# Attention outputs of each head turned by crossbar DMA transposes instead of TensorE transposes

### What does this kernel compute?

```python
def reference(x, w_dq, w_uq, w_dkv, w_ukv, w_out, w_gate, w_up, w_down):
    xn = _layernorm(x)                       # x: 2 x 4096 x 2048
    q = heads(xn @ w_dq.T @ w_uq.T)          # 16 heads of 128
    k, v = split_heads(xn @ w_dkv.T @ w_ukv.T)
    attn = softmax(causal(q @ k.T / sqrt(128)))
    out = join_heads(attn @ v)               # tokens x (16 * 128)
    attention = out @ w_out.T
    # ternary weights, activations rounded to 8 bits per token
    ffn = bitlinear(silu(bitlinear(xn, w_gate)) * bitlinear(xn, w_up), w_down)
    return x + attention + ffn
```

### What was edited?

The item "o" is gone from the fill lists (and with it the transposes on TensorE and the copies on VectorE). SP issues one `dma_start_transpose` per head from onrm to otall, between its weight loads: for heads 0 to 12 after the load of block 10, 15, 21 and so on (`TURN_AT`), for head 13 behind the last of these loads, for head 14 ahead of gate tile 1, for head 15 after gate and up tile 2. The next normalise waits for the transfer of the head before; the first `gate_first` and the out-projection wait for all 16. The remaining items are spread over 28 half slots of a head in place of 30.

```diff
@@ -47,15 +47,13 @@
 
 def items_of(h):
     fl = [f for j in range(4, 8) for f in (("k", h, j), ("v", h, j))]
-    if h >= 1:
-        fl = fl[:3] + [("o", h - 1, 0)] + fl[3:]
     if h == HN - 1:
-        return fl[:5] + [("s", h, 0)] + fl[5:6] + [("s", h, 1)] + fl[6:]
+        return fl[:4] + [("s", h, 0)] + fl[4:5] + [("s", h, 1)] + fl[5:]
     return fl + [f for j in range(4) for f in (("k", h + 1, j), ("v", h + 1, j))]
 
 
 FIRST_ITEMS = [f for j in range(4) for f in (("k", 0, j), ("v", 0, j))]
-ALL_ITEMS = FIRST_ITEMS + [f for h in range(HN) for f in items_of(h)] + [("o", HN - 1, 0)]
+ALL_ITEMS = FIRST_ITEMS + [f for h in range(HN) for f in items_of(h)]
 ITEM_NO = {f: i + 1 for i, f in enumerate(ALL_ITEMS)}
 NITEM = len(ALL_ITEMS)
 LAST_FILL = ITEM_NO["v", HN - 1, 7]
@@ -71,7 +69,8 @@
 EVAC_AT = [j + (1 if j < 8 else 2 if j < 12 else 3) for j in range(NKC)]
 OWN_AT = [1 + 3 * it // 2 for it in range(8)]
 
-FILL_AT = {1 + k * 35 // 30: (2 + k // 2, 2 * (k % 2)) for k in range(30)}
+TURN_AT = [(11 * h + 1) // 2 + 4 for h in range(1, HN - 2)]
+FILL_AT = {1 + k * 35 // 28: (2 + k // 2, 2 * (k % 2)) for k in range(28)}
 
 H_SLOT = [4 + p if p < 4 else (p + 2) % 4 if p < 22 else p % 2 for p in range(FH // 2 - 2)]
 H_USE = [1 + H_SLOT[:p].count(s) for p, s in enumerate(H_SLOT)]
@@ -189,7 +188,6 @@
     pp = tuple(nc.alloc_psum_tensor("pp%d" % i, [128, 1024], F32) for i in range(4))
     banks = tuple(pp[i // 2][:, 512 * (i % 2):512 * (i % 2) + 512] for i in range(8))
 
-    obank = pp[1].ap().bitcast(BF16)[:, 1024:2048]
     tbanks = tuple(pp[2 + i // 2].ap().bitcast(BF16)[:, 1024 * (i % 2):1024 * (i % 2) + 1024] for i in range(4))
 
     stack = contextlib.ExitStack()
@@ -206,7 +204,7 @@
     tp_mm, tp_v, dkv_mm, dkv_s = sem("tp_mm"), sem("tp_v"), sem("dkv_mm"), sem("dkv_s")
     xo_ld, xqn_s, xqm_v, xq_sc, xqr_s, xq_v = ((sem("xo_ld0"), sem("xo_ld1")), sem("xqn_s"), sem("xqm_v"),
                                                sem("xq_sc"), sem("xqr_s"), sem("xq_v"))
-    xt_mm, xt_v, xqs_o = sem("xt_mm"), sem("xt_v"), (sem("xqs_o0"), sem("xqs_o1"))
+    xt_mm, xt_v, xqs_o, ot_o = sem("xt_mm"), sem("xt_v"), (sem("xqs_o0"), sem("xqs_o1")), sem("ot_o")
     qp_mm, qp_ev = sem("qp_mm"), sem("qp_ev")
     p_in, p_u = tuple(sem("p_in%d" % i) for i in range(3)), sem("p_u")
     v_in, p_v = tuple(sem("v_in%d" % i) for i in range(V_RING)), sem("p_v")
@@ -328,6 +326,11 @@
                 e.wait_ge(ut_s, n - 2)
             e.dma_start(out=ust[:, n % 2, :], in_=wu_d[n]).then_inc(uw_in[n % 2], 16)
 
+        def turn_out(h):
+            e.wait_ge(nr_v, 3 * (h + 1))
+            e.dma_start_transpose(out=otall[:, h, :].rearrange("p (u c) -> p u c", c=128),
+                                  in_=onrm.ap().rearrange("p u c -> p (u c)")).then_inc(ot_o, 16)
+
         for b in range(NV):
             if b == NV - 6:
                 e.wait_ge(kv_ev, ITEM_NO["v", 11, 7])
@@ -336,17 +339,24 @@
             if b >= V_RING:
                 e.wait_ge(p_v, 2 * (b - V_RING + 1))
             e.dma_start(out=svr[:, b % V_RING, :], in_=scale_blocks[V_FIRST + b]).then_inc(v_in[b % V_RING], 16)
+            if b in TURN_AT:
+                turn_out(TURN_AT.index(b))
+        for h in range(len(TURN_AT), HN - 2):
+            turn_out(h)
         e.wait_ge(p_v, 2 * NV)
         e.wait_ge(xqs_o[0], 64)
         e.wait_ge(xqs_o[1], 64)
         e.dma_start(out=xqfm.ap().rearrange("p t f c -> p t (f c)"), in_=xqs_d.rearrange("t p c -> p t c")
                     ).then_inc(xqf_in, 16)
+        turn_out(HN - 2)
         load_gate(1)
         e.wait_ge(kv_ev, LAST_FILL)
         load_up(1)
         for n in range(2, FH):
             load_gate(n)
             load_up(n)
+            if n == 2:
+                turn_out(HN - 1)
 
         def load_h(p):
             if p in (0, 1):
@@ -729,9 +739,6 @@
             elif kind == "v":
                 e.tensor_copy(out=vg[:, i % 2, 4 * j:4 * j + 4, 0:128],
                               in_=banks[bank_no].rearrange("p (j c) -> p j c", c=128)).then_inc(kv_ev, 1)
-            elif kind == "o":
-                e.tensor_copy(out=otall[:, i, :], in_=obank if bank_no == 3 else tbanks[bank_no - 4]
-                              ).then_inc(kv_ev, 1)
             elif j == 0:
                 e.tensor_copy(out=auxs[0:1, 4:6], in_=banks[bank_no][0:1, 0:2]).then_inc(kv_ev, 1)
             else:
@@ -748,7 +755,7 @@
             if 0 in groups:
                 e.wait_ge(pv_mm, NT * (h + 1))
                 if h >= 1:
-                    e.wait_ge(kv_mm, ITEM_NO["o", h - 1, 0])
+                    e.wait_ge(ot_o, 16 * h)
                     e.wait_ge(nr_v, 3 * h)
                 for g in range(3):
                     e.reciprocal(out=cols[g].unsqueeze(2), in_=sums_out[g][:, :, 128:129]).then_inc(rc_v, 1)
@@ -804,6 +811,8 @@
         def gate_first(n):
             e.wait_ge(m2, n + 1)
             e.wait_ge(s1_s, n + 1)
+            if n == 0:
+                e.wait_ge(ot_o, 16 * HN)
             if n >= 2:
                 e.wait_ge(hm_v, n - 1)
             e.tensor_tensor(out=gs[:, n % 2, 0:512], in0=banks[n % 2], in1=p1s[:, n % 2, :], op=ALU.add
@@ -940,7 +949,6 @@
         token_sum(4)
         s1_sum(0)
         s4_sum(0)
-        item_evac(("o", HN - 1, 0), 3)
         clip_gate(1)
         clip_up(1)
         for st in range(FH + 1):
@@ -1188,13 +1196,7 @@
 
         def fill_mm(f, bank_no, lo, hi):
             kind, i, j = f
-            if kind == "o":
-                if lo == 0:
-                    e.wait_ge(nr_v, 3 * (i + 1))
-                out = obank if bank_no == 3 else tbanks[bank_no - 4]
-                for u in range(2 * lo, 2 * hi):
-                    mm = e.transpose(out=out[:, 128 * u:128 * u + 128], in_=onrm[:, u, :], identity=identb[:])
-            elif kind == "s":
+            if kind == "s":
                 if hi < 4:
                     return
                 if j == 0:
@@ -1269,7 +1271,7 @@
             mm.then_inc(pv_mm, 1)
 
         def scale_rows():
-            e.wait_ge(kv_ev, NITEM - 1)
+            e.wait_ge(kv_ev, NITEM)
             e.wait_ge(sg_v, 8)
             for half in range(2):
                 e.matmul(out=banks[6 + half], lhsT=onesf[:],
@@ -1330,6 +1332,8 @@
             product(6 + n % 2, ws[:, 1, :, :], tsum[:, 1, :, :, :], False, m6)
 
         def prod2(n):
+            if n == 0:
+                e.wait_ge(nr_v, 3 * HN)
             if n >= 2:
                 e.wait_ge(c11_v, n - 1)
             product(n % 2, gate_w(n, 1), own(0, 1), True, m2)
@@ -1357,7 +1361,6 @@
                 prod6(n)
                 prod2(n)
             else:
-                fill_mm(("o", HN - 1, 0), 3, 0, 4)
                 prod2(n)
                 prod6(n)
             prod4(n)
@@ -1377,7 +1380,7 @@
             out_half(oc, 0)
             out_half(oc, 1)
 
-        e.wait_ge(kv_ev, NITEM)
+        e.wait_ge(ot_o, 16 * HN)
         e.wait_ge(wo_in[0], 16)
         out_half(0, 0)
         prod3(FH - 1)
```

### What did one profiled run look like?

How to read it: one execution, slowest core, us unless ns; L and a number is a source line. 1 busy time by engine, 2 the same in 40 slices (tenths; PEclk the granted TensorE clock), 3 DMA queues, 4 the chain that set the end, 5 groups by cost and what they waited for, 6 DMA issues and landing times.

```text
span 2196.3 us, 42069 instructions; the slowest of 8 cores (2188.8 to 2196.3 us)
## 1 busy us (share of the span) xinstructions
PE 2139.5 (97%) x13596; PEld 1127.4 (51%) x13596; DVE 1400.7 (64%) x1999; ACT 1324.1 (60%) x1593; POOL 131.9 (6%) x248
## 2 busy tenths in 40 slices
PE   4999999999999999999999999999999999999998
PEld 3554445777677775444444444444444444444443
DVE  6973535888788878777777777777766544322221
ACT  4663424778777777777777777777734454332220
POOL 0000010001000000000000000000001000000000
PEclk9999999999999999999999999999999999999999
DMA  9886999999899966999999999999759987955561
GB/s 275 250 233 152 236 245 275 279 286 277 278 300 277 286 210 229 321 305 304 304 304 305 304 311 299 306 303 301 231 161 243 277 298 264 306 213 200 199 210 43
DMA packets 93327, 571.13 MB, mean 260 GB/s; under 512 B 10626, under 2 KB 10626, under 8 KB 35266
## 3 DMA queue, kind: packets, MB, share of 16 engines
q1 hardware_dynamic: 59074, 398.81, 55.3%
q0 software_dynamic: 34048, 169.62, 28.9%
HBM read 547.42 MB, written 48.23 MB: 271 GB/s over the span
## 4 chain that ended last, share of the span: by engine, by line
PE 96%; DMA 1%; DVE 1%; issue 1%; ACT 1%; DVEq 0%; SPq 0%; ACTq 0%
PE pp L1302 35%; PE pp L1432 14%; PE pp L1171 8%; PE pp L1266 5%; PE pp L1217 5%; PE pp L1422 5%; PE pp L1368 5%; PE pp L1213 5%; PE pp L1142 4%; PE pp L1242 3%; PE pp L1240 2%; DMA xr<-xk 1%; PE pp L1441 1%; PE pp L1129 1%; PE pp L1244 1%
## 5 line engine op out<-in xcount | busy, mean ns | idle before, releaser
L551 ACT ACTIVATE ptile<-pp 128x512 bf16<-128x512 f32 x576 | 304.6, 562 | 129.1 <-PE pp L1242 53.1
L1302 PE MATMUL pp<-xqfm,tw 128*128 128x512 f16 x1024 | 241.9, 379 | 0.1
L1302 PE MATMUL pp<-tsum,ws 128*128 128x512 f16 x1024 | 241.9, 379 | 0.0
L1302 PE MATMUL pp<-xqfm,ws 128*128 128x512 f16 x1024 | 231.6, 379 | 0.0
L618 ACT ACTIVATE td2i<-dst,thr 128x2048 int16<-128x2048 f32 x48 | 96.1, 2002 | 209.4 <-PE pp L1432 159.9
L1266 PE MATMUL pp<-vg,ptile 128*128 128x129 bf16 x2112 | 215.2, 220 | 4.6 <-issue 3.2
L721 DVE TENSOR_REDUCE accTw<-svr 128x1 f32<-128x1024 f32 x160 | 193.3, 1208 | 0.0
L1266 PEld LDWEIGHTS pp<-vg,ptile 128*128 128x128 bf16 x2112 | 153.9, 98 | 68.2 <-issue 11.7
L997 DVE TENSOR_SCALAR td<-td2i 128x2048 bf16<-128x2048 int16 x48 | 33.3, 694 | 215.0 <-ACT td2i L618 214.9
L567 ACT ACTIVATE twi<-gst,thr 128x2048 int16<-128x2048 f32 x63 | 126.1, 2002 | 69.7 <-PE pp L1302 68.9
L1432 PE MATMUL pp<-hqa,td 128*128 128x512 bf16 x748 | 163.4, 379 | 1.7 <-DVE hst L1074 1.7
(11 more groups left out here) (181 smaller groups left out, 3455.4 us busy)
## 6 DMA issues: line engine op xcount, KB each, us to landing
gst<-wgt SPq DMA_DIRECT2D x64, 1024.0 KB, 8.8
ust<-wut SPq DMA_DIRECT2D x64, 1024.0 KB, 10.2
dst<-wdt SPq DMA_DIRECT2D x64, 1024.0 KB, 5.4
sgb<-wdt POOLq DMA_DIRECT2D x58, 1024.0 KB, 8.3
svr<-wgt SPq DMA_DIRECT2D x46, 1024.0 KB, 13.4
svr<-wut SPq DMA_DIRECT2D x34, 1024.0 KB, 9.4
xr<-xk SPq DMA_DIRECT2D x32, 1024.0 KB, 10.2
ssr<-wut POOLq DMA_DIRECT2D x60, 512.0 KB, 11.2
```

The source lines that it names most:

```text
L551: e.activation(out=ptile[:, n % 4, q0:512], in_=banks[3 + n % 3][:, q0:512], func=AF.Exp, scale=SCALE, bias=EXPB).then_inc(ex_s, 1)
L1302: mm = e.matmul(out=banks[bank_no], lhsT=weights[:, fc, :], rhs=tokens[:, :, fc, :], start=(start and fc == 0), stop=(fc == 7), skip_group ...
```

### How long did it take before?

| | before |
|---|---|
| median of 3 runs | 2197.5 us (2195.31 to 2347.99) |
| profiled execution, its own time | 2197.86 us |
| its span, slowest core | 2196.3 us (cores: 2188.8 to 2196.3) |
| PE busy | 2139.5 us, 97% |
| DVE busy | 1400.7 us, 64% |
| ACT busy | 1324.1 us, 60% |
| chain that ended last | PE 96%, DMA 1%, DVE 1%, issue 1%, ACT 1% |
| DMA | 571.13 MB, mean 260 GB/s |

### What was predicted before the run?

The prediction took TensorE to bound the attention heads, with VectorE off the path: 2197.5 - 12.2 (removed transposes) + 3 (hand-over and denser DMA) = about 2188 us, range 2178 to 2226.

### Faster or slower?

New time over old: 1.0149, so slower.

The change made the kernel slower by 1.5%: the ratio to the kernel before is 1.0149, 95% interval [1.0135, 1.0164]. It took 2227.97, 2230.95 and 2233.30 us, against 2195 to 2200 us before. In some executions of every kernel here one die (cores 0 to 3, or 4 to 7) ran at a lower clock and the time was some per cent longer, so the times and cores compared are those without that.

What follows compares the result with a forecast made beforehand.

Steps and rivals of the forecast that it cites:

- TensorE sets the pace, so what leaves it leaves the time: Attention heads, 400 to 860 us: TensorE busy 137.1 and 138.6 of 140 us, so removing its transposes shortens the kernel.
- The 12.2 us: TensorE in the heads: busy time of the 128 removed transposes, all taken to be on the path and saved.
- What leaves VectorE alone does not change the time: VectorE in the heads: the 16 removed copies of 679 ns lie off the path and save nothing.
- A transfer that queues behind one block and lands like one: Each head's 256 KB crossbar transfer lands within some 20 us, before normalise needs onrm free, so the saving stays.
- 3 us for the hand-over and denser DMA together: Loss taken for the first gate_first waiting on the last transfer, and for denser DMA: 3 us added.
- The svr sums waited 0.0 us, so there is some slack: VectorE's svr sums in the heads waited 0.0 us for blocks landing 13.4 or 9.4 us after issue: some slack.
- At a granted clock of 0.99 and 1.00: TensorE's granted clock in the two middle 140 us stretches of the heads, as profiled before the change.
- The way to a slower end, rings run dry because a transfer holds the DMA engines: Heads: a transfer costing two 1 MB blocks' DMA time adds 6.0 us to each of 15 heads, 90 us: 2275 us.
- the likeliest case: Whole kernel within 2% of the time before, chance 0.83; forecast 2188 us, with 3 us taken back for transfers.
- Its lower price: Heads, slower end: a transfer holds the DMA engines for one block's 3.9 us, giving 2217 us.
- The last transfer's wait at the hand-over: Hand-over to the feed-forward products: first gate_first waits for the last transfer, part of the 3 us taken back.
- The estimate made from it, 10.5 us for eight in turn: Crossbar time per head: 1309 ns for one 128x128 bf16 block, eight in turn an estimated 10.5 us.

### Why was the prediction wrong?

The prediction was 2188 us, faster by some 10 us, with a range of 2178 to 2226 us; about 2231 us was measured, slower by 1.5%. The main cause of the measured outcome is the crossbar form of the 16 transfers in a DMA system that was already 0.92 to 0.95 busy: with them the kernel took 2228 to 2233 us, without them 2199.8 and 2201.2 us, and with a plain DMA copy of the same 256 KB at the same place and with the same waits 2201.4 us. So about 30 us hang on the form of the transfer. With the crossbar kept and the feed-forward weight loads into svr halved, the kernel took 2200.4 us, so it takes the crowded DMA system too. The second cause is an order on VectorE, worth 11.5 us where no transfers are.

- "TensorE sets the pace, so what leaves it leaves the time" held. With the transposes removed, no transfers added, and the svr sums (VectorE's sums over those loads) placed well, the kernel took 2189.0 us, ratio 0.9958 [0.9943, 0.9973]. The gain is about 9 us, where the prediction took 12.2. The 12.2 us is 128 matmuls at 95 ns of busy time each; on the chain, eight matmuls of 128 columns take 0.45 us, which makes 7 us for the 128, and the chain of the kernel before gives the transposes 1.6% of the 460 us of the heads, 7.4 us. So the busy time overstated this term, as did the mean of 219 ns that the profile gives for one of them.
- "What leaves VectorE alone does not change the time" overlooked order. A head's list had 17 items with "o" and has 16 without, and the svr sums are placed by item number, the last one behind the sixteenth. So it now comes after the last item and stands right before normalise, and TensorE waits for normalise. In the kernel without transfers these are 14 waits of about 0.6 us, and moving three sums a head one place forward was worth 2200.5 - 2189.0 = 11.5 us: more than the removal itself brings. The sum had no such term.
- "A transfer that queues behind one block and lands like one", with 3 us for the hand-over and denser DMA together, is the step that failed: the transfers cost about 30 us. A crossbar transfer lands in 3.0 us when nothing else moves, which looks harmless, but in 14.3 us in the median and 31.4 us at worst among the weight loads, and it holds SP's queue for 1.2 to 10.2 us (a plain copy 0.47 us). Its 1,024 packets of 256 B stretched, in one case, over 21.6 us, and in that stretch the core moved 162 GB/s where the kernel before moved 296. The loads behind it came late: one svr block landed after 27.9 us, where 13.4 was the median before.
- "The svr sums waited 0.0 us, so there is some slack" read too much from a zero. The ring of four 1 MB blocks was just enough. With the transfers the sums waited 16.1 us in the slowest core and 2.2 to 16.3 us over the eight. VectorE runs in program order, so normalise stood behind such a sum, and TensorE stood for up to 10.4 us.
- The prediction had no term for TensorE stopping of itself. With the transfers it stood for 7.8 to 24.4 us a core, 17.6 us at one time, where the profile shows nothing that it waited for; without them for 0.0 to 3.9 us. Of the 22 such stops over 1.5 us, 19 ended 1.2 to 1.9 us after a packet of the DMA queue for instructions was done. That late instructions are the reason is inferred from these times.
- "At a granted clock of 0.99 and 1.00" did not last either: over the two middle stretches of 140 us it was 0.95 and 0.96, which is 0.05 x 140 + 0.04 x 140 = 12.6 us of full clock, against 1.4 us before. Some 4 us of it fell while TensorE stood anyway, so about 9 us is what the clock cost. With the svr loads halved and every crossbar transfer kept, no sum waited, the clock stayed at 0.99 to 1.00, and the kernel took 2200.4 us.
- The way to a slower end, rings run dry because a transfer holds the DMA engines, was right in part, and was given a chance of 0.16 for over 2%; the likeliest case gave it 3 us. Its lower price took one block's DMA time a transfer, 3.9 us less 1.8 us of idle time, in 15 heads: 31.5 us, for 2217 us. The transfers cost about 30 us, which is near, but partly by luck: the ring ran dry three times in the slowest core and not in every head, and much of the loss came by the stops and the clock. What lies between 2217 and 2231 us is the order on VectorE and the smaller gain of the removal.
- The last transfer's wait at the hand-over, for which the 3 us stood in part, does not show: it was issued at 884.4 us and landed 11.1 us later, and in the slowest core no wait for it is in the profile.

The Trainium skill ("VectorE: DVE Perf Modes", "The three transpose paths") gives 1309 ns for one 128x128 block by the crossbar. The estimate made from it, 10.5 us for eight in turn, is not what an idle system shows: all eight landed in 3.0 us. The Trainium skill ("Advanced Engine Details and Errata", "X-Bar Transpose (TRN2)") says that such transfers are as fast as regular ones. Here they are not: among the loads SP was held up to 10.2 us by one and 0.70 us at most by a plain copy of the same size, and the kernels differ by 30 us. The Trainium skill ("DMA: Bandwidth & Descriptors", "Issuing engines are not separate DMA queues") has all issuing engines share the same 16 DMA engines. The trace agrees: in the 22 us in which one transfer was drawn out, GpSimd's queue took 75% of the engines' time for 2.76 MB, where the kernel before gave it 43.6% for 2.31 MB, and SP's queue moved 0.75 MB in place of 4.15.

How the 30 us divide can be estimated for the slowest core against the slowest core of the kernel without transfers, 400 to 860 us: TensorE waited 21.8 - 8.1 = 13.7 us longer for normalise and stood 11.5 - 3.9 = 7.6 us longer without a releaser, and the clock took about 9 us. Together that is some 30 us, where the two cores' spans differ by 2226.0 - 2198.3 = 27.7 us. The wait of the next head's normalise for the transfer that still reads onrm is worth little: with a second onrm buffer the cores took 2220.0 us in the median, against 2221.8 us.

What stays open: whether the turning or the small packets of 256 B hold the DMA engines, since no run moved such packets without the crossbar; and whether late instructions are what stops TensorE. The cost of the sum before normalise does not add to the transfers' cost either: moving it with the transfers in place gave 2233 to 2239 us, so nothing came back.

### What carries over to other kernels?

Moving a transpose from TensorE to the DMA system is no gift where that system is nearly full: price it by a transfer among the loads, not by one alone, and ask which in-order engine stands at the loads behind it. A wait of 0.0 us says that a ring holds, not by how much; its room is the time between a block's issue and its use less its landing. Look in every core, and also for idle time of TensorE that nothing released: here the slowest core showed the late loads and another core a stop of 17.6 us without any. And when an item leaves a list that other work is placed by, look at what now comes last before the hand-over: here that was worth 11.5 us, more than the 9 us that the item gave.

### What did the runs show of the hardware?

- A crossbar transfer of 256 KB bf16 from SBUF to SBUF takes 1,024 packets of 256 B; alone it lands in 3.0 us, of which its packets take 1.4 us. Among 1 MB loads the same packets took 4.4 to 21.6 us in the slowest core.
- Issuing it holds SP for 1.22 us alone and for up to 10.16 us with loads ahead of it in the queue; a plain copy of the same size, also among the loads, holds it for 0.47 to 0.70 us.
- In the changed kernel 19 of the 22 stops of TensorE over 1.5 us that show no releaser ended 1.2 to 1.9 us after a 16 KB packet of the instruction queue was done; the longest took 17.6 us.
- During a TensorE stop of 10 us the granted clock fell to 1.2 GHz: in the slowest core TensorE stood from 528.3 to 538.7 us, having been busy at full clock before, and the clock was 0.50 from 531.8 us on for 10.2 us, so also over the first 3 us of work after the stop.

```profile
531.80:542.00 10.20, 3.33 (x15) 1.84 (x16) 5.08 (x10) 1.04 (x3) 0.00 (x0) 0.50 0.97 367
```
